# Packing the expert offsets of 90 tiles four to a word, on TensorE's registers

### What is the reference?

```python
gates = softmax(xf @ router_w)                 # 4096 tokens, 14 experts
top_v, top_i = top_k(gates, 2)
masked = zeros_like(gates).at[arange(N)[:, None], top_i].set(top_v)
masked = masked / (masked.sum(-1) + EPS)
# for every expert: silu(rmsnorm(xf) * rms_w @ W1) @ W2, with W1 128x256 and W2 256x128
routed = vmap(lambda rw, W1, W2: _ffn(xf, rw, W1, W2))(rms_w, w1, w2)
routed_out = einsum('end,ne->nd', routed, masked)
shared = vmap(...)(rms_w_s, w1_s, w2_s).sum(0)  # two shared experts, for all tokens
x = x + routed_out + shared
```

### What does the change do?

Before, 48 registers hold one offset each: two loads ahead of the first slot fill them, and two loads ahead of slot 49 fill 42 of them anew. After, 23 registers hold four offsets each, 4 bits apart, and one load ahead of the first slot fills them all. VectorE packs the offsets of both halves in three instructions after the second half's plan (with the last part padded by zeros). Ahead of the W1 product of each tile, behind the waits of its slot, TensorE takes the tile's offset out by a mask, and, but for the last 23 tiles, shifts the word down by 4 bits. VectorE's two conversions to integers, one per half, go; `plan_ready` is raised once, by the last packing instruction.

```diff
+PACKED = 4
+CODE = 16
+HELD = -(-ALL_TILES // PACKED)
...
-        tile_e = sb("tile_e", [1, ALL_TILES])
-        w_offset = sb("w_offset", [1, LAG + ALL_TILES + LAG], U32)
+        tile_e = sb("tile_e", [1, PACKED * HELD])
+        packed, w_offset = sb("packed", [1, HELD]), sb("w_offset", [1, HELD], U32)
...
                 then(nc.vector.tensor_scalar(tiles, tiles, float(ROUTED - 1), float(HID), ALU.min, ALU.mult))
-                nc.vector.tensor_copy(w_offset[:, LAG + h * TILES:LAG + (h + 1) * TILES], tiles).then_inc(plan_ready, 1)
+
+            def pack():
+
+                part = [tile_e[:, k * HELD:(k + 1) * HELD] for k in range(PACKED)]
+                then(nc.vector.scalar_tensor_tensor(packed[:], part[3], float(CODE), part[2], ALU.mult, ALU.add))
+                then(nc.vector.scalar_tensor_tensor(packed[:], packed[:], float(CODE), part[1], ALU.mult, ALU.add))
+                nc.vector.scalar_tensor_tensor(w_offset[:], packed[:], float(CODE), part[0], ALU.mult, ALU.add)\
+                    .then_inc(plan_ready, 1)
...
-            HELD = TILES + LAG - 1
-            registers = [pe.alloc_register(f"w_offset_{n}") for n in range(HELD)]
+            registers = [pe.alloc_register(f"w_offsets_{n}") for n in range(HELD)]
...
-            def load_experts(first, count):
-
-                for r in range(0, count, count // 2):
-                    pe.reg_load(registers[r:r + count // 2], w_offset[0:1, LAG + first + r:LAG + first + r + count // 2])
-                for r in range(count):
-                    offsets[first + r] = pe.snap(registers[r], min_val=0, max_val=(ROUTED - 1) * HID)
+            def unpack(n):
+
+                held, one = registers[n % HELD], pe.alloc_register(f"w_offset_{n}")
+                pe.reg_alu(one, held, (CODE - 1) * HID, ALU.bitwise_and)
+                if n + HELD < ALL_TILES:
+                    pe.reg_alu(held, held, CODE.bit_length() - 1, ALU.logical_shift_right)
+                offsets[n] = pe.snap(one, donate=True, min_val=0, max_val=(ROUTED - 1) * HID)
...
                     if s.has(1):
+                        unpack(s.count(-1))
                         h, r = bank(3 + s.k % 3)[:, 0:HID], (s.k - 1) % 3
                         cols = bass.ds(offsets[s.count(-1)], HID)
...
-            pe.wait_ge(plan_ready, 2)
+            pe.wait_ge(plan_ready, 1)
...
-            load_experts(0, HELD)
+            pe.reg_load(registers, w_offset[:])
             for n in range(ALL_TILES + LAG):
-                if n == HELD + 1:
-                    load_experts(HELD, ALL_TILES - HELD)
                 tile_slot(Tile(n % TURN, n // TURN))
```

More of the change, by code:

```diff
@@ L76 @@
 LAG = 4
+PACKED = 4
+CODE = 16
+HELD = -(-ALL_TILES // PACKED)
+assert ROUTED <= CODE and HID * CODE ** PACKED <= 2 ** 24
 HALF_GROUPS = HALF // G
@@ L1120, in _ @@
             nc.vector.memset(ones_h[:], 1.0)
-            then(nc.vector.memset(w_offset[:], 0))
+            then(nc.vector.memset(tile_e[:], 0.0))
             for_groups(dve, correlate, {GROUPS + 1: lambda: scale_tokens(0)})
@@ L1132, in _ @@
             plan(1)
+            pack()
             add_shared(3, 5)
```

### What does the profiler show before the change?

How to read it: one execution, slowest core, us unless ns; L and a number is a source line. 1 busy time by engine, 2 the same in 40 slices (tenths; PEclk the granted TensorE clock), 3 DMA queues, 4 the chain that set the end, 5 groups by cost and what they waited for, 6 DMA issues and landing times.

```text
span 774.3 us, 25728 instructions
## 1 busy us (share of the span) xinstructions
PE 651.9 (84%) x9669; PEld 555.8 (72%) x9669; DVE 550.9 (71%) x1663; ACT 444.8 (57%) x1664; POOL 423.2 (55%) x385
## 2 busy tenths in 40 slices
PE   1677899999999999999987789937893999699980
PEld 1366788888888888888876567625682899599750
DVE  5969789889889889888744379996843666378322
ACT  3258878778778778778767356516531344244420
POOL 2644868668667667667642411050277760464374
PEclk9979999999999999999999989968968899899995
DMA  8960000000000000000002500000011453355332
GB/s 267 267 202 3 5 3 3 4 3 3 4 3 3 4 3 3 4 3 3 4 2 72 148 1 1 0 1 1 15 52 61 136 162 108 87 156 137 109 80 61
DMA packets 58611, 42.25 MB, mean 55 GB/s; under 512 B 5882, under 2 KB 53762, under 8 KB 58500
## 3 DMA queue, kind: packets, MB, share of 16 engines
q1 hardware_dynamic: 53952, 31.17, 14.0%
q0 software_dynamic: 4096, 8.40, 3.7%
q10 hardware_dynamic: 452, 1.13, 0.4%
HBM read 22.59 MB, written 18.09 MB: 53 GB/s over the span
## 4 chain that ended last, share of the span: by engine, by line
PE 60%; DVE 13%; POOL 10%; issue 9%; ACT 4%; DMA 3%; DVEq 0%; POOLq 0%; ACTq 0%; SPq 0%
PE banks L1262 8%; PE banks L1305 6%; PE banks L1576 5%; PE banks L1219 4%; PE banks L1277 4%; POOL x_rows L486 4%; PE banks L1320 4%; POOL arena_c L503 4%; PE banks L1221 3%; PE banks L1220 3%; PE banks L1285 3%; PE banks L1560 3%; PE banks L1571 2%; PE banks L1328 2%; PE banks L1246 2%
## 5 line engine op out<-in xcount | busy, mean ns | idle before, releaser
L559 ACT ACTIVATE arena_b<-banks,negmax 128x128 f32<-128x128 f32 (+1 forms) x512 | 168.7, 369 | 4.9 <-DVE negmax L870 4.9
L420 POOL TENSOR_TENSOR arena_a<-arena_a 128x1024 f32<-128x1024 f32 x64 | 152.9, 2391 | 29.7 <-DVE arena_a L854 29.7
L426 POOL TENSOR_TENSOR arena_b<-arena_b,rsums 128x384 f32<-128x384 f32 x128 | 103.5, 831 | 94.8 <-DVE rsums L880 94.8
L854 DVE TENSOR_TENSOR arena_a<-banks,tabs 128x1024 f32<-128x1024 f32 x128 | 150.2, 1214 | 1.4 <-PE banks L1221 1.0
L559 ACT ACTIVATION_READ_ACCUMULATOR arena_b<-banks,negmax 128x1 f32 x512 | 121.2, 237 | 0.0
L569 ACT ACTIVATE arena_b<-banks 128x384 f32<-128x384 f32 x128 | 56.8, 500 | 74.1 <-PE banks L1305 73.9
L503 POOL DMA_INDIRECT arena_c<-y_rows,dest x64 | 60.7, 949 | 68.4 <-DMA y_rows<-arena_a 42.1
L486 POOL DMA_INDIRECT x_rows<-arena_c,dest x64 | 62.4, 975 | 56.9 <-DVE dest L1102 37.6
L715 ACT ACTIVATE arena_a<-banks 128x256 f32<-128x256 f32 x90 | 34.5, 384 | 86.1 <-PE banks L1576 67.1
L1262 PE MATMUL banks<-wo_sb,arena_c 128*128 128x128 f32 x512 | 65.8, 283 | 5.6 <-ACT arena_c L577 2.1
L1262 PEld LDWEIGHTS banks<-wo_sb,arena_c 128*128 128x128 f32 x512 | 60.7, 195 | 10.8 <-issue 8.5
(11 more groups left out here) (211 smaller groups left out, 1608.9 us busy)
## 6 DMA issues: line engine op xcount, KB each, us to landing
x_rows<-zeros SPq DMA_DIRECT2D x2, 2880.0 KB, 17.1
arena_a<-x_rows SPq DMA_DIRECT2D x30, 192.0 KB
y_rows<-arena_a SPq DMA_DIRECT2D x30, 192.0 KB, 2.2
xs<-in_x SPq DMA_DIRECT2D x4, 512.0 KB, 11.9
arena_b<-in_w SPq DMA_DIRECT2D x1, 2048.0 KB, 8.3
out_x<-xs SPq DMA_DIRECT2D x8, 256.0 KB, 2.6
x_rows<-arena_c,dest POOLq DMA_INDIRECT x64, 2.2
arena_c<-y_rows,dest POOLq DMA_INDIRECT x64, 2.5
```

The lines of the kernel that those rows point to most:

```text
L420: nc.gpsimd.tensor_tensor(qkT[:, s % 2, a], parts[:, m % 2, 0], parts[:, m % 2, 1], ALU.add).then_inc(rope_done, 1)
L426: nc.gpsimd.tensor_tensor(blocks, blocks, rsums[:, t % 2, a].unsqueeze(2).broadcast_to([P, BLOCKS, HT]), ALU.mult)\
L559: last = nc.scalar.activation(probs[:, t % 2, a, stretch(n)], bank(S_BANK + a)[:, stretch(n)], ACT.Exp, bias=negmax[:, a, n:n + 1], accum_ ...
L854: nc.vector.tensor_tensor(parts[:, m % 2].rearrange("p u h (n t) -> p (u h) n t", t=2 * T)[:, two], raw.unsqueeze(1).broadcast_to([P, 2, G ...
```

### What were the times without the change?

| what | us |
|---|---|
| median of 3 runs | 778.24 |
| profiled execution, its own time | 776.14 |
| its span in the profile | 774.3 |
| PE busy | 651.9 (84%) |
| DVE busy | 550.9 (71%) |
| ACT busy | 444.8 (57%) |
| POOL busy | 423.2 (55%) |

### What did the forecast say?

The prediction took TensorE to bound the tile stage, busy 20.00 of 20.00 us. From 778.2 us it took off 8.2 won and added 4.7 for register instructions, giving 774.7, so it said 774.5 us, range 768 to 781.

### What happened to the run time?

Run time went down by 0.5%.

The changed kernel takes 771.45 us, the median of 20 runs from 769.16 to 775.77; the kernel before, run in turn with it, takes 775.6 us (20 runs, 773.03 to 781.33). The ratio is 0.995, with a 95% interval from 0.9934 to 0.9965. So the change wins about 4 us, and the 778.24 us of the three runs known before lay high in the kernel's own spread.

The account below looks back on a forecast made before the run.

Parts of the forecast that it names:

- the hole: In the tile stage, two loads ahead of slot 49 leave TensorE 7.48 us without a matmul; with the clock, 8.8 us.
- the slow return of the clock: From 668 to 690 us TensorE's clock is 0.93, so about 1.3 us more go.
- its upper bound for a register instruction: The load's 7.48 us over 42 registers, 0.18 us each, as the most one register instruction could take.
- the unpacking: 157 register instructions between the wait for VectorE and the W1 product, 0.03 us net each, 4.7 us in all.
- The second limit: Third chunk's combine, at 709.19 us, can't move ahead of the DMA landed by 701.00; cuts 8.8 to about 8.2 us.
- VectorE's packing: Three tiny VectorE instructions, well ahead of the first tile, claimed to cost nothing.
- The way to the other side: Each register instruction takes 0.08 us, all on the path: 12.6 us against 8.2 won, and 782.6 us.

### Why was the prediction right, and where two of its steps were off?

**Outcome.** The forecast was a gain of about 3.5 us net (774.7 from 778.2 us) with 774.5 us as the likeliest time and a range from 768 to 781 us. Measured were 771.45 us against 775.6, a gain of 4.1 us, ratio 0.995 [0.9934, 0.9965]. The main cause: the second filling of the registers, which stopped TensorE in the middle of the tile stage, is gone, worth 9.1 us, and about half of that, 4.6 us, is given back, because the mask and the shift stand behind a wait that the next product follows at once. (A slot below is one step of TensorE's pipeline over the 90 tiles; the tiles are counted from 1.)

**What the hole was worth.** The prediction put the stretch without a matmul at 7.48 us, plus 1.3 us for the slow return of the clock behind it, 8.8 in all. In the trace before, the three slots from tile 48 to tile 51 take 12.77 us where three ordinary ones take 3.63 (3 x 1.21): 9.1 us. After, those three take 3.72. This step held: 9.1 us against 8.8. From 660 to 668 us TensorE's granted clock is 0.77 and from 668 to 690 us 0.93 before, and 1.00 in both after, so here the idle stretch of 7.5 us cost 1.6 us more than itself; how much of that is the clock alone was not tried. What fills the hole is less even than the prediction took it to be, when it spread the 7.48 us over 42 registers as 0.18 each, its upper bound for a register instruction. The first of the two loads of 21 registers took 1.65 us, most of it beside products already issued, the second 5.35 us, and five register instructions with what stands between them 1.1 us more; loads of a single register took 0.31 us, and the one load of 23 registers in the changed kernel 2.46. Why the second load was so long stays open. There is one trace of it, but over all runs the kernel with a single filling, and mask and shift ahead of the wait, is 10 us faster than the kernel before.

**What the unpacking costs.** The prediction took 157 register instructions at an estimated 0.03 us net, 4.7 us. With the same instructions moved ahead of the wait, the tile stage took 107.62 us from the first W1 weight load to the last, against 112.24 in the changed kernel: 4.6 us. The sum was right, but by luck: no row stood under the 0.03, and the estimate treated all 157 alike. Take as the gap the time from the end of VectorE's copy to the weight load of the next W1 product. Of the two, the mask costs 0.10 us of gap and the shift 0.03, as the shift shares the instruction that works out the address (gaps of 0.13 us with neither, 0.23 with the mask alone, 0.26 with both, 0.36 with a second mask). About half of a gap lands on a slot: 0.13 more of gap made a slot 0.06 longer (1.208 to 1.265 us), and 0.23 more made it 0.11 longer (1.316). The reading for this half is that VectorE's copy for one slot is made from transposes that TensorE did ahead of the products of the slot before, so that the round from TensorE to VectorE and back spans two slots; two neighbouring slots together take 2.39 us in the kernel before (median), 2.51 in the changed one and 2.62 with the second mask, so that the whole 0.13 and 0.23 us of gap land on two slots. The round was argued, the half was measured.

**The second limit.** This step failed. In the tile stage GpSimd also gathers the first half's results in four chunks, and VectorE adds each chunk to the residual (the combine). The prediction cut 8.8 to 8.2 us because the combine of the third chunk, at 709.19 us in the kernel before, could not move ahead of the gathers that had landed by 701.00, when the fourth chunk's gathers start. With the unpacking ahead of the wait the whole worth of the hole came, 9.4 us in the tile stage (117.02 to 107.62), the fourth chunk's gather started at 697.50, and that combine stood at 698.74 us. From the timelines of GpSimd and VectorE of that kernel:

```profile
697.50 0.94 POOL L507 DMA_INDIRECT arena_c<-y_rows,dest  x1 [1.75 <-DMA arena_c<-y_rows,dest]
...
698.74 0.35 DVE L1168 SCALAR_TENSOR_TENSOR xs<-arena_c,best_n,xs  x1
```

The gathers did not stay put. GpSimd waited 1.75 us there for the gather ahead, where it waited 3.71 us before; from the first gather to this one passed 35.1 us (662.44 to 697.50), before 37.4 (663.57 to 701.00). Why the landings are quicker was not tried. The limit is near, though: in the changed kernel these 35.1 us were 38.1, the fourth chunk's gather started at 702.74, and the same combine waited for the landing, but only for 0.38 us, and still 6.3 us earlier than in the kernel before:

```profile
702.85 0.35 DVE L1168 SCALAR_TENSOR_TENSOR xs<-arena_c,best_n,xs  x1 [0.38 <-DMA arena_c<-y_rows,dest]
```

**VectorE's packing** was said to cost nothing. Its three instructions take 0.17 us each and end at 585.66 us, 13 us ahead of the first tile's transpose at 598.83. This held:

```profile
585.08 0.17 DVE L1119 SCALAR_TENSOR_TENSOR packed<-tile_e 1x23 f32<-1x23 f32 x1
585.28 0.17 DVE L1120 SCALAR_TENSOR_TENSOR packed<-packed,tile_e 1x23 f32<-1x23 f32 x1
585.49 0.17 DVE L1121 SCALAR_TENSOR_TENSOR w_offset<-packed,tile_e 1x23 uint32<-1x23 f32 x1
```

**The way to the other side** was 0.08 us for each register instruction, all of it on the path. The mask alone costs more than that, 0.10 us, but only half of a gap is paid. With one more mask for each tile the kernel took 775.0 us, ratio 0.9992: the margin of the change is a single register instruction.

### What carries over to other kernels?

A register instruction costs by where it stands: put what doesn't depend on the awaited data (here a mask and a shift) ahead of the wait, where the engine's queue would idle; here that took 0.13 us for the two out of a round between two engines and brought the gain from 4 to 10 us. A load of many registers holds up TensorE's queue, here 1.65 to 5.35 us for 21 registers, so fill them before a stage starts, under a wait that is there anyway: the 2.46 us of the changed kernel's one load lie in 12.5 us of waiting for the first tiles. And where an engine reads as 100% busy, count its instructions in equal windows: x167 against x160 showed a loss that the busy share hid.

### What was not expected of the hardware?

A register instruction behind a semaphore wait takes as much as 0.10 us of latency on TensorE, nearly as long as a W1 product in this stage (0.12 us), while the same instruction ahead of the wait costs nothing that shows (a mean slot of 1.201 us against 1.208 in the kernel before). A shift that shares the address instruction takes 0.03. Two loads of 21 registers each, one behind the other in TensorE's queue, took 1.65 and 5.35 us. Waits of GpSimd for its own gathers went from 2.10, 2.56 and 3.71 us before to 3.20, 2.40 and 3.35 us in the changed kernel and 2.39, 1.74 and 1.75 us with the unpacking ahead of the wait, for the same transfers. The runs say the reason of neither.
